# Norm statistics moved into the loop of the preceding stage, weights fetched in groups, and a store per batch, in a kernel of twelve stages

### What is the reference?

```
x = x + L0_attn(layernorm(x), ...)
x = x + L0_xattn(layernorm(x), mask, ctx, ...)
x = x + L0_ffn(layernorm(x), ...)
...                     # the same for L1, L2, L3: attn, xattn, ffn
x = x + L3_ffn(layernorm(x), ...)      # experts and a shared part
return x
# layernorm: (x - mean) / sqrt(var + 1e-5) over the 256 columns
```

### What was edited?

Statistics and roots exist twice, one set read by the present stage and one written for the next. A stage takes the statistics of batch b right behind its residual addition (`count`), in its own loop. In its tail it makes mean, variance and root of batches 0 to 14 (`vector`, `scalar`, `finish`) and, except in L3_xattn, the normed rows of batch 0 (`first`). The next stage takes only the last batch's statistics at its head.

```diff
 class Norm:
     def vector(self, dve):
-        stats_vector(kit, dve, step)
-        dve.tensor_copy(kit.rstd[:, :], kit.meanvar[:, :, 1]).then_inc(self.found, 1)
+        self.step(dve.bn_stats(kit.stat[:, B - 1, :], kit.x[:, B - 1, :]))
+        moments_vector(kit, dve, self.step, B - 1, B, kit.meanvar)
+        dve.tensor_copy(kit.rstd[:, B - 1:B], kit.meanvar[:, B - 1:B, 1]).then_inc(self.found, 1)
+    def finish(self, dve):
+        kit, rstd = self.kit, self.kit.rstd[:, B - 1:B]
         dve.wait_ge(self.root, 1)
...
+class Leaving:
+    def count(self, dve, b):
+        x, stat = self.kit.x, self.kit.stat
+        dve.bn_stats(stat[:, bass.ds(b, 1), :], x[:, bass.ds(b, 1), :]).then_inc(self.counted.sem, 1)
+    def vector(self, dve, step):
+        dve.wait_ge(self.counted.sem, B - 1)
+        moments_vector(self.kit, dve, step, 0, B - 1, self.meanvar)
+        dve.tensor_copy(self.rstd[:, 0:B - 1], self.meanvar[:, 0:B - 1, 1]).then_inc(self.found, 1)
...
+    def finish(self, dve, step):
+        rstd = self.rstd[:, 0:B - 1]
+        dve.wait_ge(self.root, 1)
+        step(dve.reciprocal(rstd, rstd))
+        refine_vector(dve, step, rstd, self.meanvar[:, 0:B - 1, 1], LN_EPS, self.kit.newton[:, 0:B - 1])
+    def first(self, dve):
+        norm_vector(self.kit, dve, 0, self.kit.xn[:, :], self.side).then_inc(self.normed, 1)
+        dve.wait_ge(self.normed, 1)
```

In the stages (L0_attn, and masked_attention as used by L1_attn and L2_attn):

```diff
 # L0_attn, VectorE
+            dve.sem_inc(normed.sem, 1)
             pre_norm.vector(dve)
...
+                if last:
+                    leaving.vector(dve, step)
                 dve.wait_ge(mixed.sem, mixed.after(b))
...
                 step(dve.tensor_tensor(kit.x[:, bass.ds(b, 1), :], kit.x[:, bass.ds(b, 1), :],
                                        bank[7][:, 0:D], ALU.add))
-
-            norm_vector(kit, dve, 0, kit.xn[:, :]).then_inc(normed.sem, 1)
+                if not last:
+                    leaving.count(dve, b)
+
             heads_of(0)
+            pre_norm.finish(dve)
...
+            leaving.finish(dve, step)
+            leaving.first(dve)
 # masked_attention, VectorE, end of a turn
                     add_residual(kit, dve, b - 1, at.y_out).then_inc(y_read.sem, 1)
                 if ahead:
                     at.maxima_vector(dve, b + 1, step)
+                if behind and at_b != B:
+                    dve.wait_ge(y_read.sem, y_read.after(b - 1))
+                    leaving.count(dve, b - 1)
```

```diff
 # L0a .. L0f in the load stage; in L1_ffn:
+            for n in ("L1f", "L2a", "L2x", "L2f", "L3a", "L3x"):
+                kit.weights[n].load(sp)
...
 # L3_ffn, last phase, SyncE
+                for b in range(B):
+                    sp.wait_ge(y_read.sem, 1 + y_read.after(b))
+                    sp.dma_start(out[b:b + 1].rearrange("b s d -> s b d"), kit.x[:, b:b + 1, :]).then_inc(stored, 16)
+                sp.wait_ge(stored, 16 * B)
...
-        store_result(kit, out)
```

More of the change, by code:

```diff
@@ L60, in __init__ @@
         self.stat = sb("stat", [128, B, 6])
-        self.meanvar = sb("meanvar", [128, B, 2])
-        self.rstd = sb("rstd", [128, B])
+        self.moments = [sb(f"meanvar{i}", [128, B, 2]) for i in range(2)]
+        self.roots = [sb(f"rstd{i}", [128, B]) for i in range(2)]
+        self.side = 1
         self.eps = sb("eps", [128, 1])
@@ L68, in __init__, with meanvar, rstd @@
         self.onesb = sb("onesb", [128, 128], BF16)
+    @property
+    def meanvar(self):
+        return self.moments[self.side]
+    @property
+    def rstd(self):
+        return self.roots[self.side]
 class Phase:
@@ L110, in load_constants, with load_part @@
     nc = kit.nc
+    PARTS = 4
+    each = B // PARTS
     with ExitStack() as ctx:
         ph = Phase(kit, ctx, "load")
-        loaded, made = ph.sem("loaded"), ph.sem("made")
+        leaving = Leaving(ph)
+        part_loaded = [ph.sem(f"part_loaded{g}") for g in range(PARTS)]
+        ident_loaded, made, dve_own, eps_made = ph.sem("ident_loaded"), ph.sem("made"), ph.sem("dve_own"), ph.sem("eps_made")
         block = ctx.enter_context(nc.Block())
+        def load_part(eng, g):
+            eng.dma_start(kit.x[:, g * each:(g + 1) * each, :],
+                          kit.dram["x"][g * each:(g + 1) * each].rearrange("b s d -> s b d")).then_inc(part_loaded[g], 16)
@@ L116, in _ @@
         @block.sync
         def _(sp):
[L118 to L122, removed]
+            load_part(sp, 0)
+            load_part(sp, 2)
+            for n in ("L0a", "L0x", "L0f"):
+                kit.weights[n].load(sp)
@@ L150, in stats_vector @@
[L150 to L160, removed]
+            for b in range(B - 1):
+                if b % each == 0:
+                    dve.wait_ge(part_loaded[b // each], 16)
+                leaving.count(dve, b)
@@ L167, in stats_vector, with norm_vector @@
     step(dve.scalar_tensor_tensor(var, half, 0.25, var, ALU.mult, ALU.add))
-def norm_vector(kit, dve, b, out):
+def norm_vector(kit, dve, b, out, side=None):
+    side = kit.side if side is None else side
     return dve.tensor_scalar(out, kit.x[:, bass.ds(b, 1), :],
-                             kit.meanvar[:, bass.ds(b, 1), 0:1], kit.rstd[:, bass.ds(b, 1)],
+                             kit.moments[side][:, bass.ds(b, 1), 0:1], kit.roots[side][:, bass.ds(b, 1)],
                              ALU.subtract, ALU.mult)
@@ new lines, with __init__, sb, take @@
+class Weights:
+    def __init__(self, group, name):
+        self.group, self.name, self.dram = group, name, group.kit.dram
+        self.loaded = group.sem(f"{name}_loaded")
+    def sb(self, name, shape, dt=F32):
+        return self.group.ctx.enter_context(self.group.nc.sbuf_tensor(f"{self.name}_{name}", shape, dt))
+    def take(self, sp, tile, source, **how):
+        sp.dma_start(tile, source, **how).then_inc(self.loaded, 16)
+    def wait(self, eng):
+        eng.wait_ge(self.loaded, 16 * self.LOADS)
@@ new lines, with __init__, load @@
+class L0xWeights(Weights):
+    LOADS = 11
+    def __init__(self, group):
+        super().__init__(group, "L0x")
+        self.wq, self.wqr, self.wk, self.wkr, self.wv, self.wo = (
+            self.sb(n, [128, C, D]) for n in ("wq", "wqr", "wk", "wkr", "wv", "wo"))
+        self.rope, self.gate = self.sb("rope", [128, 4, C, 128]), self.sb("gate", [128, 32])
+        self.headmask, self.rowselect = self.sb("headmask", [128, 4]), self.sb("rowselect", [128, 4])
+    def load(self, sp):
+        dram = self.dram
+        for tile, name in ((self.wq, "Wq"), (self.wqr, "Wq_rot"), (self.wk, "Wk"), (self.wkr, "Wk_rot"), (self.wv, "Wv"), (self.wo, "Wo")):
+            self.take(sp, tile[:, :, :], chunked(dram[f"L0_xattn_{name}"]))
+        self.take(sp, self.rope[:, 0:2, :, :], dram["c_rope8q"])
+        self.take(sp, self.rope[:, 2:4, :, :], dram["c_rope8"])
+        self.take(sp, self.gate[:, :], row(dram["L0_xattn_gate"].rearrange("a h b c -> (a h b c)")).to_broadcast([128, 32]))
+        self.take(sp, self.headmask[:, :], dram["c_tilemask8"])
+        self.take(sp, self.rowselect[:, :], dram["c_rowselect"])
@@ new lines, with __init__, load @@
+class L0fWeights(Weights):
+    LOADS = 4
+    def __init__(self, group):
+        super().__init__(group, "L0f")
+        F = 1024
+        self.raw = {n: self.sb(f"{n}_raw", [128, k, m]) for n, k, m in (("wg", C, F), ("wu", C, F), ("wd", F // 128, D))}
+        self.lnw = self.sb("lnw", [128, F])
+    def load(self, sp):
+        for n, source in (("wg", "w_gate"), ("wu", "w_up"), ("wd", "w_down")):
+            self.take(sp, self.raw[n][:, :, :], chunked(self.dram[f"L0_ffn_{source}"]))
+        self.take(sp, self.lnw[:, :], row(self.dram["L0_ffn_ln_weight"]).to_broadcast([128, 1024]))
@@ new lines, with __init__, load @@
+class L2fWeights(Weights):
+    LOADS = 6
+    def __init__(self, group):
+        super().__init__(group, "L2f")
+        F = 512
+        self.w1, self.w2, self.w3 = self.sb("w1", [128, C, F]), self.sb("w2", [128, F // 128, F]), self.sb("w3", [128, F // 128, D])
+        self.b1, self.b2, self.b3 = self.sb("b1", [128, F // 128]), self.sb("b2", [128, F // 128]), self.sb("b3", [128, D])
+    def load(self, sp):
+        dram = self.dram
+        for t, n in ((self.w1, "W1"), (self.w2, "W2"), (self.w3, "W3")):
+            self.take(sp, t[:, :, :], chunked(dram[f"L2_ffn_{n}"]))
+        for t, n in ((self.b1, "b1"), (self.b2, "b2")):
+            self.take(sp, t[:, :], dram[f"L2_ffn_{n}"].rearrange("(c p) -> p c", p=128), allow_slow_non_contiguous=True)
+        self.take(sp, self.b3[:, :], spread_row(dram["L2_ffn_b3"]))
@@ L263, in L0_attn @@
         block = ctx.enter_context(nc.Block())
[L265 to L272, removed]
         @block.tensor
         def _(pe):
-            pe.wait_ge(loaded, 80)
+            weights.wait(pe)
             def turn(b):
@@ L333, in _ @@
             batch(B - 1, last=True)
+            leaving.scalar(act)
         @block.gpsimd
         def _(pool):
-            pool.wait_ge(loaded, 80)
+            weights.wait(pool)
```

(121 more changed lines are left out.)

488 lines of the change are left out of this document (291 added, 197 removed).

### Where does the old version spend its time?

One profiled execution on the slowest core, in us unless ns is written; L12 is line 12 of the kernel. 1 busy time (PEld: TensorE's weight loads), 2 busy tenths in 40 slices (PEclk: granted clock), 3 DMA queues, 4 the chain that ended last, 5 costly groups with the idle time before them and its releaser, 6 DMA issues. The chain is left out here.

```text
span 4296.3 us, 79304 instructions
## 1 busy us (share of the span) xinstructions
PE 3333.0 (78%) x29440; PEld 2447.9 (57%) x29440; DVE 2603.7 (61%) x6770; ACT 1749.1 (41%) x3870; POOL 93.6 (2%) x86
## 2 busy tenths in 40 slices
PE   5577777734484989889888896487996799678998
PEld 4455555411263566566566664265886667545787
DVE  4554454478767667776777676666882178466132
ACT  2234333357431566666666664132442244220011
POOL 0000000000001000000000000000100000000000
PEclk9799999865697999999999998697878899889599
DMA  1000000000300000000000000000000000141100
GB/s 32 31 16 20 20 16 20 7 34 0 135 0 9 2 2 1 1 2 1 2 1 1 2 1 4 18 0 23 15 13 21 23 1 0 38 123 35 41 0 20
DMA packets 85654, 79.13 MB, mean 18 GB/s; under 512 B 12688, under 2 KB 78832, under 8 KB 84976
## 3 DMA queue, kind: packets, MB, share of 16 engines
q1 hardware_dynamic: 85488, 76.69, 6.0%
HBM read 74.57 MB, written 2.10 MB: 18 GB/s over the span
## 5 line engine op out<-in xcount | busy, mean ns | idle before, releaser
L2662 PE MATMUL bank<-L1w_w,L1x_xqT 128*128 128x512 f32 x640 | 304.4, 599 | 1.4 <-DVE L1x_xqT L2952 1.4
L2725 PE MATMUL bank<-L1w_wp,L1x_catT 128*128 128x256 f32 x1024 | 244.0, 381 | 12.1 <-ACT L1x_catT L2839 12.1
L774 ACT ACTIVATE L0x_P<-bank,L0x_level 128x512 f32<-128x512 f32 x256 | 155.1, 688 | 191.8 <-PE bank L724 191.8
L2958 DVE TENSOR_REDUCE L1x_ssq<-L1x_square 128x4 f32<-128x512 f32 x192 | 131.6, 685 | 156.9 <-ACT L1x_square L2801 153.0
L180 PE MATMUL bank<-ident,xn 128*128 128x128 f32 x320 | 72.9, 312 | 191.8 <-DVE xn L172 162.2
L2833 ACT ACTIVATE L1x_cat<-bank,L1x_osum 128x128 f32<-128x128 f32 x512 | 146.4, 369 | 170.4 <-DVE L1x_osum L2989 170.4
L2725 PEld LDWEIGHTS bank<-L1w_wp,L1x_catT 128*128 128x128 f32 x1024 | 186.8, 190 | 49.2 <-ACT L1x_catT L2839 15.0
L790 DVE TENSOR_REDUCE L0x_top<-bank 128x4 f32<-128x512 f32 x256 | 159.0, 684 | 77.5 <-PE bank L702 75.8
L2710 PE MATMUL bank<-L1x_v,L1x_PT 128*128 128x129 f32 x1024 | 147.2, 286 | 65.7 <-ACT L1x_PT L2828 65.7
L2801 ACT ACTIVATE L1x_square<-bank 128x512 f32<-128x512 f32 x192 | 115.7, 603 | 156.2 <-PE bank L2662 156.2
L2811 ACT ACTIVATE L1x_hatT<-bank,L1x_affine 128x512 f32<-128x512 f32 x192 | 148.8, 775 | 68.2 <-PE bank L2684 66.2
(11 more groups left out here) (643 smaller groups left out, 8021.8 us busy)
## 6 DMA issues: line engine op xcount, KB each, us to landing
L0x_mask<-in_maskrows SPq DMA_DIRECT2D x16, 512.0 KB, 3.6
L3w_wg<-in_L_ffn_Wg SPq DMA_DIRECT2D x8, 704.0 KB, 8.5
L3w_wu<-in_L_ffn_Wu SPq DMA_DIRECT2D x8, 704.0 KB, 10.2
L1w_wp<-in_L_xattn_wproj SPq DMA_DIRECT2D x1, 4096.0 KB, 29.0
L3x_ctxT<-in_ctxT SPq DMA_DIRECT2D x32, 128.0 KB, 2.1
L3w_wd<-in_L_ffn_Wd SPq DMA_DIRECT2D x8, 512.0 KB, 9.6
x_sb<-in_x SPq DMA_DIRECT2D x16, 128.0 KB, 2.1
L0x_ctxT<-in_ctxT SPq DMA_DIRECT2D x16, 128.0 KB, 2.1
```

The lines of the kernel that those rows point to most:

```text
L774: act.activation(self.P[:, i % 2, r, :], self.work_bank[r][:, :], ACT.Exp, bias=self.level[:, :]).then_inc(self.p_ready.sem, 1)
L2662: last = pe.matmul(made_bank[n % 4][:, :], inputs(SOURCE[n], k), w[:, k, 4 * n:4 * n + 4, :], start=(k == 0), stop=(k == C - 1))
L2725: last = pe.matmul(y_bank[:, 0:D], catT[:, j, :], wp[:, 4 * m + j, :], start=(m == 0 and j == 0), stop=(m == MG - 1 and j == 3))
L2958: dve.tensor_reduce(ssq[:, 4 * n:4 * n + 4], square[:, n % 2, :].rearrange("p (h e) -> p h e", h=4), X, ALU.add).then_inc(sum_ready.sem, 1)
```

### How long did it take before?

| | |
|---|---|
| time, median of 3 runs | 4300.21 us (4295.96 to 4310.12) |
| span of the profiled execution | 4296.3 us, granted clock 0.885 |
| TensorE matmuls busy | 3333.0 us (78%) |
| VectorE busy | 2603.7 us (61%) |
| ScalarE busy | 1749.1 us (41%) |
| GpSimd busy | 93.6 us (2%) |
| DMA traffic | 79.13 MB, mean 18 GB/s |
| statistics of one batch (BATCH_NORM_STATS2, L156) | x192, 407 to 428 ns |
| roots (L230) | x12, first at 24.5 us, last at 3827.3 us |

### What happened to the run time?

Change in run time: -1.6%.

The changed kernel takes 4231.29 us (median of 4 runs, 4226.08 to 4242.06) where the kernel before takes 4300.09 us: the ratio is 0.9843, with a 95% interval of 0.9824 to 0.9861. That is 68.8 us less, 1.6%. The forecast was 4224 us, in a range of 4180 to 4265 us.

The account below looks back on a forecast made before the run. The bound was taken to be each stage's head, where TensorE stands still. Heads and start 122 us plus end 12 us make 134, less 58 for statistics, moments and roots: 76 us gained, 4224 us, range 4180 to 4265 us.

Parts of the forecast that it names:

- Start, L3_xattn and L3_ffn: Kernel start and the heads of these two stages: together 27 us gained.
- L0_xattn 15 us: Head of L0_xattn, where 18.7 us pass between its last matmul and first transpose: about 15 us gained.
- L0_ffn, L2_attn, L2_xattn and L3_attn 10 us each: Heads of these four stages: 10 us gained at each, judged by the gaps.
- L2_ffn 25 us: Head of L2_ffn, where transposes waited 19.9 us for the last load: 25 us gained.
- L1_attn, L1_xattn and L1_ffn 5 us each: Heads of these three stages: 5 us gained at each, judged by the gaps.
- All heads and the start: All stage heads and the kernel start: some 122 us gained, about 3 us of head staying at each boundary.
- The end: Sixteen stores issued over 12.5 us behind the last residual: with one left there, 12 us go.
- Statistics in the loops: Loops of eleven stages, 15 batches at about 0.45 us: 74 us if VectorE always binds, two thirds counted, 50 us.
- Tails: Moments and roots moved into the stages' tails: some 8 us more.
- The strongest way to the other side: Every stage a tight VectorE chain: 0.8 us a batch, 132 us; preloads crowd first loads, boundaries give only 120: 4312 us.

### Why was the prediction right, and where a term of it was not?

A stage's head is the time from the last residual addition of the stage ahead to its own first one; the start is the time up to the very first one. The loop goes from a stage's first residual addition to its fifteenth, the tail from there to the sixteenth. The main cause is that the two chains that a stage's head waited for, the norm on VectorE and the loads of the weights, were taken out of it together. Start and heads became 98.3 us shorter in the profiled spans, and the end 13.1 us; the statistics in the loops and the moments in the tails gave 39.4 us back; 72.0 us remain, and the timed medians differ by 68.8 us (4300.09 to 4231.29).

Of these 72.0 us, 8.5 are not the change's. In that one profile TensorE was granted a higher clock in the phase of L3_ffn's experts, which took 82.3 us instead of 90.8. Without them start and heads gave 89.8 us and the spans differ by 63.5 us, which the interval of the timed ratio (60 to 76 us) holds as well.

That the two parts need each other is shown by leaving out one at a time. With every stage loading its own weights again the kernel took 4296.07 us, 0.9988 of the kernel before. With the statistics back at the heads and the weights in groups it took 4275.97 us, 0.9945. The change with both has 0.9843. Start and heads together lose 28.2 us with the first alone (3.0 of them by the experts' clock, whose phase took 87.8 us), 13.9 us with the second alone, and 98.3 us with both. Heads by stage, us:

| stage | before | own loads | statistics at the head | the change |
|---|---|---|---|---|
| L0_ffn | 63.9 | 64.6 | 60.8 | 52.7 |
| L2_attn | 40.1 | 40.7 | 38.6 | 30.0 |
| L2_ffn | 24.5 | 26.2 | 24.5 | 17.0 |
| L3_attn | 55.1 | 55.3 | 52.2 | 41.1 |
| L0_xattn | 83.9 | 75.8 | 75.4 | 69.7 |
| L2_xattn | 65.1 | 61.1 | 65.6 | 54.3 |
| L3_xattn | 69.7 | 63.1 | 66.3 | 57.9 |
| L1_ffn | 22.3 | 17.5 | 21.8 | 17.4 |

In the first four, two chains ran side by side and were nearly equally long, so shortening one shows the other. L3_attn shows it best: from the last residual to its first transpose it took 13.8 us before, 14.1 us with its own loads, 11.1 us with its statistics at the head, and 1.7 us with neither. It does not hold everywhere: L1_ffn's whole gain is the norm's, and L0_xattn gained 8 us by either part.

L0_xattn has a third part of the change in it. In the kernel before, VectorE filled tiles of the attention heads between the roots and the normed rows of batch 0:

```profile
205.31 0.27 DVE L670 MEMSET L0x_parts<- 128x256 uint32 x1
...
211.10 0.09 DVE L674 MEMSET L0x_v<- 128x32 f32 x1
```

These fills took 5.9 us there, and 1.7 us each in L1_attn, L2_attn and L3_attn. The change gave them to GpSimd, and they stayed there in every kernel that was run. L0_xattn's first transpose came 18.7 us behind the last residual before, 12.9 us with its own loads, 11.1 us with its statistics at the head and 3.1 us with the change. So VectorE's chain with the fills was the longer one there, by nearly 6 us, and of the 19.5 us that the heads gained with the statistics at the head up to some 10 us may be the fills' and not the loads'. No kernel moves the fills alone, so their share is not measured.

Both of the kernels with one part left out kept the stores per batch, worth 13 us at the end. Taking those off by arithmetic, the change without the weights ahead and without these stores would have cost some 11 us in the profiled span (4294.1 + 13.1 against 4296.3), or 6 us by the medians (4296.07 + 13.1 against 4303.07). That kernel was not run.

A shorter wait has a second effect. In the six microseconds behind L3_attn's first transpose the granted clock was 1.00 with the change, 0.56 with the statistics at the head and 0.57 with its own loads, which are 2.4 GHz throughout against mostly 1.2 GHz. The windows of the three, in that order (window, length, busy us of PE, weight loads, VectorE, ScalarE, GpSimd, granted clock, DMA share, GB/s):

```profile
3389.00:3395.00 6.00, 4.86 (x39) 4.46 (x40) 4.59 (x20) 3.80 (x6) 1.18 (x5) 1.00 0.01 3
```

```profile
3424.50:3430.50 6.00, 5.44 (x27) 5.07 (x28) 0.30 (x1) 3.51 (x5) 0.00 (x0) 0.56 0.01 3
```

```profile
3449.00:3455.00 6.00, 5.48 (x28) 5.08 (x29) 1.23 (x7) 3.70 (x6) 0.00 (x0) 0.57 0.00 0
```

There TensorE had waited 1.8 us against 11.1 and 14.2 us, and eight projections took 1.06 us against 1.91 us. So a part of a head's gain lies behind the first transpose: L3_attn's head to the first residual became 14.0 us shorter, the wait only 12.1 us. The Trainium skill, in "TensorE: Matmul & The Clock Gate", under "HAM oscillation — how this bites in real kernels", says that a matmul kernel whose TensorE waits for DMA between tiles is put back to the slow clock and starts each tile cold; these three windows agree: behind the two long waits the clock was low, behind the short one it was not.

The forecast was a sum: gains of the heads and the end, less what the statistics cost in the loops and the moments in the tails. Its terms, one by one, forecast first:

- **Start, L3_xattn and L3_ffn: 27 us forecast, 27.0 us in the profile** (2.2, 11.8 and 13.0), 18.5 us without the experts' clock. The start gave only 2.2 us, and even that is not sure: with the stores put back at the end, which leaves the start as it is with the change, it took 40.9 us, as before. The normed rows of batch 0 were ready at 16.6 us, but the load stage's barrier came at 22 us, since SyncE was issuing the loads of three stages until 21.4 us. VectorE's and SyncE's timelines with the change:

```profile
16.18 0.41 DVE L183 TENSOR_SCALAR xn<-x_sb,meanvar,rstd 128x256 f32<-128x256 f32 x1
22.31 0.43 DVE L235 BATCH_NORM_STATS2 stat<-x_sb 128x6 f32<-128x256 f32 x1 [5.72 <-PEq L98]
```

```profile
16.52 4.88 SPq L297 DMA_DIRECT2D L0f_lnw<-in_L_ffn_ln_weight  x1
```

- **L0_xattn 15 us: 14.2 us. L0_ffn, L2_attn, L2_xattn and L3_attn 10 us each: 11.1, 10.1, 10.8 and 14.0 us.** Right, and 4 us too low for L3_attn.
- **L2_ffn 25 us: 7.5 us.** This is the largest miss. The forecast took the 19.9 us that a transpose waited "for the last load" as a cost that this load added to the head. It was the whole idle time of TensorE, which began in the tail of the stage ahead, and the load was only the last name on it. In the kernel before the last residual, the normed rows and the transpose stand so:

```profile
3244.50 0.43 DVE L625 TENSOR_TENSOR x_sb<-x_sb,L2x_o 128x256 f32<-128x256 f32 x1
...
3254.96 0.41 DVE L172 TENSOR_SCALAR xn<-x_sb,meanvar,rstd 128x256 f32<-128x256 f32 x1 [0.15 <-DVE rstd L210]
...
3255.52 0.66 PE L180 MATMUL bank<-ident,xn 128*128 128x128 f32 x2 [19.90 <-DMA L2f_b<-in_L_ffn_b]
```

  The normed rows ended at 3255.4 us, just ahead of the transpose. With the weights loaded ahead and the statistics at the head, TensorE idled just as long there, under the other name:

```profile
3251.45 0.66 PE L191 MATMUL bank<-ident,xn 128*128 128x128 f32 x2 [19.94 <-DVE xn L183]
```

  From the last residual to the first transpose it was 11.0 us, and 3.3 us with the change, so 7.7 us was all there was.
- **L1_attn, L1_xattn and L1_ffn 5 us each: longer by 0.8 and 0.4 us, and 4.9 us shorter.** L1_attn still loads its weights at its head, and so does L1_xattn, which the description of the change doesn't name, with a part of its own. VectorE reaches the point earlier and waits there, in the timeline with the change (idle at the line's end):

```profile
1134.15 0.69 DVE L1577 CAST L1a_maskb<-L1a_mask 128x1024 bf16<-128x1024 f32 x1 [9.03 <-DMA L1a_rowselect<-in_c_rowselect]
...
1338.82 6.55 DVE L3185 RECIPROCAL L1x_in_inv<-L1x_in_inv 128x1024 f32<-128x1024 f32 x1 [6.57 <-DMA L1x_affine<-in_L_xattn_kxln_b]
```

  The same two waits were 0.88 and 0.39 us before. The time of the norm went into a wait for DMA, as it did where every stage loaded its own weights.
- **All heads and the start 122 us: 98.3 us.** Too high by 24 us, through the two items above, and by 32 us without the experts' clock.
- **The end 12 us: 13.1 us.** Right, and the kernel with its sixteen stores put back behind the last stage shows it: it took 4248.12 us, with 16.5 us behind the last residual against 3.4 us.
- **Statistics in the loops 50 us: 33.2 us.** The mechanism was right: with the statistics taken out of the loops and put in a row into the tails, the kernel took 4246.35 us and the loops fell to 4.6 us over those of the kernel before. The size was not. L0_ffn (6.1 us), L3_xattn (5.8 us) and L2_xattn (7.0 us) pay for 14 instructions of 0.43 us nearly in full or more; but L1_ffn, named as one that would, paid 1.3 us, L1_attn and L2_attn 2.5 and 2.2 us, and L0_xattn none. L0_attn's 4.8 us are not surely the statistics': without any in it, its loop took 146.6 us with the row in the tails and 149.4 us with the statistics at the head, against 145.4 us before and 150.2 us with the change. Nor are the 1.7 and 1.8 us of L2_ffn and L3_attn, which stayed when the statistics went into the tails (143.5 and 197.5 us, against 143.6 and 197.4 us with the change).
- **Tails 8 us: 6.2 us.** Right.

The heads' gain was forecast 24 us too high and the loops' cost 17 us too high; with the tails (2 us) and the end (1 us) the errors cancelled but for 4 us in the profiled spans, 7 us in the medians. That the time of the sum, 4224 us, is so near to the measured one is in part luck.

The strongest way to the other side was a cost of 0.8 us a batch in every stage, which would have given 4312 us. It did not come: the costliest loop grew by 7.0 us in 14 batches, 0.5 us each.

### What carries over to other kernels?

Where a head waits for two things, look for the second arm before pricing the first: a wait row names only what came last, and its length counts from when the engine fell idle, so measure from the last work of the stage ahead instead. List everything that an engine does in the head, fills included, as each is a part of its arm. Price a part of a change by the arm that is left: with the stores per batch in each, a kernel with the statistics moved and its own loads was 0.1% faster than the one before, one with the loads ahead and the statistics at the heads 0.6%, and the one with both 1.6%. In this kernel, small instructions moved from a head into a loop cost their full length in three stages of eleven and less in the others (in L3_xattn, which paid in full, the next instruction of the chain stands right behind on the same engine); spread over the loops they cost less (39 us with the moments) than in one row in the tails (49 us).

### What did the runs show of the hardware?

- Issuing takes the queue's time. SyncE's 22 loads of the load stage kept it busy from 0.75 to 21.4 us: most took 0.43 to 0.72 us of the queue, but four took 1.15, 2.26, 2.46 and 4.88 us, and why these did is open. They held the barrier 5.7 us longer than VectorE needed; the last one, of 4.88 us, was for L0_ffn, whose head comes at about 850 us.
- The phase of the experts ran at a granted clock of 0.50 in the profiles of before, of the statistics at the head and in the tail and of the stores at the end, at 0.52 with own loads and at 0.56 with the change, with the same matmuls: 90.7 to 90.8, 87.8 and 82.3 us. In the profiles of before, of own loads and of the change TensorE ran the same matmuls with the same gaps in the 30 us ahead of it, and in all six profiles it then stood idle for 5.0 to 5.1 us; why one execution was granted more is open. The 8.5 us are half of the spread of the changed kernel's runs (4226 to 4242 us).
- The last store, issued at 4221.42 us, let the kernel end 2.9 us later. The Trainium skill, in "DMA: Bandwidth & Descriptors", under "Anatomy of one DMA — SWDGE (gpsimd) path", puts the fixed part of a transfer on another queue at about 2.0 us, most of it the receipt of the write; the 2.9 us hold 128 KB of data and a barrier besides, and don't contradict it.
